# Two indirect stores in flight instead of a whole routing step: a metaformer block with routed experts on one core

## The chip, the cores and the metric

The kernel runs on one core of a Trainium2 chip. The metric is the device time of one execution in microseconds. The kernel before the change took 1154.57 us (median of three runs, 1152.88 to 1155.44).

## What is computed

The input is an image batch of shape (2, 256, 56, 56), so 6272 tokens of 256 channels. A neighbourhood attention (window 7 x 7, 8 heads, with a relative position bias) with its projection is added to the input. Then each token is normalised and goes to two of eight experts:

```python
xf = x.reshape(-1, D)
gate_logits = xf @ Wg + bg
top_w, top_i = jax.lax.top_k(gate_logits, TOP_K)      # TOP_K = 2
top_w = jax.nn.softmax(top_w, axis=-1)
w_dense = jnp.sum(jax.nn.one_hot(top_i, E, dtype=xf.dtype) * top_w[..., None], axis=1)
for e in range(E):                                    # E = 8
    h = jax.nn.gelu(xf @ W1[e] + b1[e], approximate=False)   # 256 -> 1024
    out = out + w_dense[:, e:e + 1] * (h @ W2[e] + b2[e])    # 1024 -> 256
```

The reference computes every expert for every token. The kernel computes only the two that were chosen, which is what the weights leave over.

## The kernel before

The program has three parts, one after the other: the projections of the attention, the attention itself, and `routed_experts`, which the change is in. Every engine has its own instruction stream, written out by hand, and the streams meet at semaphores. A DMA adds 16 to its semaphore when it has landed.

`routed_experts` has two stages. The **routing** goes over the 49 groups of 128 tokens in 14 steps (`SIZES`: 1, 2, eleven times 4, and 2 groups). In each step SP loads the attention's rows and the input's rows, PE turns and projects the attention, DVE adds it to the input and takes the statistics, ACT normalises (`xn`), PE turns the result and computes the gate's logits. DVE picks the two best experts (`choose`, line 1680 and after) and, with a prefix sum that PE makes by matmul (`rank`), the row in the memory buffer `slots` where each choice goes (`place`, up to line 1715, which raises `row_ok`). ACT and DVE write the token's high and low half, its number and its logits into a row of 273 words in `xs` (`high_half` at line 1499, `low_half` at line 1720). `xs` is a ring of six steps (`XS_RING`).

GpSimd (POOL in the profile) then stores the rows. A step of four groups has eight stores, two for each group, as each token goes to two experts. Each store is an indirect DMA of 128 rows whose places stand in `slot` (line 1571). All stores of a step are issued one behind the other with no wait between them, and add to the semaphore of the step's place in the ring, `sent[s]`. Whoever needs the rows, or the ring's place again, waits for those semaphores: ACT in `high_half` and DVE in `choose` for the stores of six steps before, SP before it loads the first tiles of the experts (for the stores of the first five steps, lines 1238 and after) and before it loads tile 8 (`EARLY`, for all stores, lines 1273 and after), and DVE before the first results of the experts (line 1917 and after), whose buffer `y_f` lies over two places of the ring.

The **expert stage** goes over 49 tiles of 256 rows. SP loads a tile (`load`, the first eight tiles at line 1220, the later ones by a transposing DMA at line 1223, four tiles ahead), PE multiplies it up (line 1393) and down (line 1407), ACT applies the gelu (line 1551), DVE splits the result into halves (line 1882) and writes the expert's result to `y_f` (line 1899, `take_y`). `y_f` has four places, so `take_y(n)` waits until the scatters of tile n - 4 have landed. POOL computes the gate weights (`weigh`, lines 1580 to 1589), multiplies the result by them (line 1603) and adds it to the output with two indirect DMAs (`scatter`, line 1595), the first of which waits until those of the tile before have landed (line 1607). All this stands in POOL's stream behind the stores of the routing. SP also loads the experts' second weights in both stages (`load_w2`, line 1201).

Of the kernel before, what the change touches and what calls it, by code (L numbers as in the profile page):

```python
# [55 lines left out]
GPS, XS_RING = 4, 6  # L56
SIZES = [1, 2] + 11 * [GPS] + [2]
STEPS_C = len(SIZES)
# [4 lines left out]
LIST_STEP, EARLY = 4, 8  # L63
# [555 lines left out]
def token_rows(t, i):  # L619

    at = sum(SIZES[:i])
    return t[at * 128:(at + SIZES[i]) * 128, :].rearrange("(g p) c -> p g c", p=128)
# [371 lines left out]
def routed_experts(nc, x, attn, w2, b1, b2, ident16, out, slots_dram, spare, carry, w1s, w2s, keep, op):  # L994

    with ExitStack() as c:
        def sb(name, shape, dt):
            return c.enter_context(nc.sbuf_tensor(name, shape, dt))

        def sem(name):  # L1000
            return c.enter_context(nc.semaphore(name))
# [5 lines left out]
        xs = sb("c_xs", [128, XS_RING, GPS, ROW], I32)  # L1007
# [11 lines left out]
        slot = sb("c_slot", [128, XS_RING, 2 * GPS], I32)  # L1019
# [51 lines left out]
        pos_ok = sem("c_pos_ok")  # L1071
        row_ok = sem("c_row_ok")
        st_x1 = [sem(f"c_st_x1{i}") for i in range(2)]
        sent = [sem(f"c_sent{i}") for i in range(XS_RING)]
        w2_ld = [sem(f"c_w2_ld{i}") for i in range(2)]
        w2_hi = sem("c_w2_hi")
        w2_free = sem("c_w2_free")
# [3 lines left out]
        def groups(i):  # L1081
            return SIZES[i]
# [1 line left out]
        def begin(i):  # L1084
            return sum(SIZES[:i])

        def sent_before(i):

            return 16 * sum(2 * groups(j) for j in range(i % XS_RING, i, XS_RING))

        def sent_through(i, s):

            return 16 * sum(2 * groups(j) for j in range(s, i + 1, XS_RING))

        def w2_part(n, p, e):
            s = p % 2
# [90 lines left out]
        with nc.Block() as block:  # L1187

            @block.sync
            def _(sp):  # L1190
                def load_a(i):
                    sp.dma_start(a_sb[:, i % 2, 0:groups(i)], token_rows(attn, i)).then_inc(a_in[i % 2], 16)

                def load_x(i):
                    sp.dma_start(x_sb[:, i % 2, 0:groups(i)], token_rows(x, i)).then_inc(x_in[i % 2], 16)

                def load_w2(p):
                    if p >= 2:
                        sp.wait_ge(w2_free, p - 1)
                    e = sp.value_load(w2_order[0:1, p // 2:p // 2 + 1], min_val=0, max_val=E - 1)  # L1200
                    sp.dma_start(w_in[:, p % 2], w2[:, bass.ds(e, 1), (p % 2) * WCH:(p % 2 + 1) * WCH
                                                    ].rearrange("p a n -> p (a n)")).then_inc(w2_ld[p % 2], 16)
# [29 lines left out]
                for i in range(STEPS_C):  # L1232
                    sp.wait_ge(add_ok, i + 1)
                    sp.dma_start(token_rows(out, i), x1[:, i % 2, 0:groups(i)]).then_inc(st_x1[i % 2], 16)
                    if i == STEPS_C - 2:
                        sp.wait_ge(list_ok, 1)
                        for s in range(LIST_STEP + 1):
                            sp.wait_ge(sent[s], sent_through(LIST_STEP, s))
                        sp.wait_ge(a_tr, STEPS_C)
                        for j in range(U):  # L1240
                            load(j)
                    if i + 2 < STEPS_C:
                        load_x(i + 2)
                    if i + 4 < STEPS_C:
                        sp.wait_ge(a_tr, i + 3)
                        load_a(i + 4)
                    if i == STEPS_C - IN_ROUTING - 2:
                        sp.wait_ge(order_ok, 1)
                        for p in range(2):
                            load_w2(p)  # L1250
                    if i:
                        for p in parts[i - 1]:
                            load_w2(p + 2)
                    if i == 1:
                        sp.dma_start(keep["b1"][:, :], b1).then_inc(keep_in, 16)
                        sp.dma_start(keep["id"][:, :], ident16).then_inc(keep_in, 16)
                        sp.dma_start(out[TOKENS:TOKENS + ST, :], x[0:ST, :]).then_inc(out_in, 16)
# [11 lines left out]
                for n in range(U, NT):  # L1269
                    if n == EARLY:  # L1270
                        sp.wait_ge(list_ok, 2)
                        for s in range(XS_RING):
                            sp.wait_ge(sent[s], sent_through(STEPS_C - 1, s))
                        sp.wait_ge(pad_in, 16 * E)
                    if n == LOOPED:
                        sp.wait_ge(spare_in, 16 * (SPARE // ST))
                        sp.wait_ge(halves_ok, 2)
                    load(n)
                    for p in parts_of_tile[n - U]:
                        if p + 2 < 2 * E:  # L1280
                            load_w2(p + 2)
                    if n == U:
                        sp.wait_ge(pad_ok, 1)
                    for e in range(3 * (n - U), min(3 * (n - U) + 3, E)):
                        row = sp.value_load(pad_no[0:1, e:e + 1], min_val=0, max_val=ROWS - HT)
                        sp.dma_start(slots_dram[bass.ds(row, HT), :], spare[0:HT, :]).then_inc(pad_in, 16)
                    if EARLY <= n < EARLY + SPARE // ST:
                        row = E * CAP + (n - EARLY) * ST
                        sp.dma_start(slots_dram[row:row + ST, :], spare).then_inc(spare_in, 16)
                    if LOOPED <= n < LOOPED + 2:  # L1290
                        load_w1(PAIR0 + n - LOOPED)
                    if NT - 3 <= n < NT - 1:
                        load_w1(PAIR0 + 2 + n - NT + 3)
# [180 lines left out]
            def _(act):  # L1474
# [19 lines left out]
                def high_half(i):  # L1494
                    n = groups(i)
                    if i >= XS_RING:
                        act.wait_ge(sent[i % XS_RING], sent_before(i))
                    act.wait_ge(xn_ok, i + 1)
                    act.copy(xs16[:, i % XS_RING, 0:n, 0:C], xn[:, i % 2, 0:n]).then_inc(hi_ok, 1)

# [63 lines left out]
            def _(pool):  # L1564
                def send_rows(i):

                    pool.wait_ge(lo_ok, i + 1)
                    pool.wait_ge(row_ok, i + 1)
                    s = i % XS_RING
                    for b in range(2 * groups(i)):  # L1570
                        pool.indirect_dma_start(out=slots_dram, out_offset=bass.IndirectOffsetOnAxis(  # L1571
                            ap=slot[:, s, b:b + 1], axis=0), in_=xs[:, s, b // 2, :], in_offset=None).then_inc(sent[s], 16)

                for i in range(STEPS_C):
                    send_rows(i)
# [67 lines left out]
            def _(dve):  # L1643
                count = [0]

                def link(ins):

                    ins.then_inc(own, 1)
                    count[0] += 1
                    dve.wait_ge(own, count[0])  # L1650
# [29 lines left out]
                def choose(i):  # L1680

                    r, s, n = i % XS_RING, i % 2, groups(i)
                    if i == 0:
                        dve.wait_ge(k_in, 80)
                        link(dve.tensor_copy(carry[:, :], base))
                    dve.wait_ge(g_ok, i + 1)
                    if i >= XS_RING:
                        dve.wait_ge(sent[r], sent_before(i))
                    lg, top = xs_f[:, r, 0:n, TAIL + 1:TAIL + 1 + E], xs_f[:, r, 0:n, TAIL + 1 + E:ROW]
                    if n < GPS:  # L1690
                        dve.memset(hot[:, s, 2 * n, :], 0.0)
                    link(dve.tensor_tensor(lg, ps_g[:, 0:n * E].rearrange("p (g e) -> p g e", g=n),
                                           b_g[:, :].rearrange("p (a e) -> p a e", a=1).to_broadcast([128, n, E]), ALU.add))
                    for g in range(n):
                        last = dve.max(top[:, g, :], lg[:, g, :])
                    link(last)
                    for g in range(n):
                        last = dve.max_index(top_i[:, g, :], top[:, g, :], lg[:, g, :])
                    link(last)
                    dve.tensor_tensor(hot[:, s, 0:2 * n, :].rearrange("p (g k) e -> p g k e", k=2),  # L1700
                                      iota.rearrange("p (a b e) -> p a b e", a=1, b=1).to_broadcast([128, n, 2, E]),
                                      top_i[:, 0:n, 0:2].rearrange("p g (k a) -> p g k a", a=1).to_broadcast([128, n, 2, E]),
                                      ALU.is_equal).then_inc(hot_ok, 1)
# [210 lines left out]
                split(0, 4, HC)  # L1914
                for p in parts_of_tile[0]:
                    low_w2(p)
                for s in range(2, 4):
                    dve.wait_ge(sent[s], sent_through(STEPS_C - 1, s))
                dve.wait_ge(b2_in, 16)
                for n in range(NT):  # L1920
                    if n + 1 < NT:
# [152 lines left out]
```

## Time and profile before

| | before |
|---|---|
| timed runs, median (range) | 1154.57 us (1152.88 to 1155.44) |
| profiled execution, span | 1203.5 us |
| PE busy | 1081.0 us, 90% of the span |
| ACT busy | 748.2 us, 62% |
| DVE busy | 734.4 us, 61% |
| POOL busy | 722.9 us, 60% |
| routing stores (line 1571) | 98, from 461.9 us to 634.0 us |

The profile is of one execution. Its span, from the first to the last instruction, is the only time that is on record for it. Engines are named PE (TensorE), DVE (VectorE), ACT (ScalarE), POOL (GpSimd) and SP (SyncE); a "q" behind a name (SPq, POOLq) is the engine's sequencer, which waits and issues. A line such as `slots<-c_xs,c_slot` names what an instruction writes and reads. A number in brackets behind an instruction is the idle time of its engine just before it, with what ended it; "issue" means that nothing which the profile shows was waited for. PE's ends are modelled. The busy time of POOL in an indirect DMA is that of the instruction; the transfer follows it.

### The profile page before, as it was taken

To read this page: it belongs to the slowest core of one execution; us is meant where nothing else is said; L and a number is where in the kernel's file an instruction comes from. 1 tells how busy PE (TensorE), PEld (TensorE's weight loads), DVE (VectorE), ACT (ScalarE), POOL (GpSimd) and SP (SyncE) were. 2 spreads that over 40 slices of the span, in tenths; PEclk is the share of its full clock that TensorE was granted. 3 is DMA by queue.
4 is the path that set the end of the run, shared out by engine and by line. 5 is a ranking of instruction groups with operands and counts; after the bars stand their busy time and mean duration, and the time that the engine had idled before them with its cause. 6 is when DMAs were issued, how large, how long until landed. Compare 5 with 4: busy or idle time off the path is not lost. (4 is left out here: it accounts for less than half of the span.)

```text
span 1203.5 us, 36681 instructions
## 1 busy us (share of the span) xinstructions
PE 1081.0 (90%) x11665; PEld 947.0 (79%) x11665; DVE 734.4 (61%) x2676; ACT 748.2 (62%) x1776; POOL 722.9 (60%) x782
## 2 busy tenths in 40 slices
PE   4898879998999979777669999999999999999995
PEld 2666669898989968666557888888888888888985
DVE  7887878899889856555646754444444444444341
ACT  3666578898889855334357655555555555555862
POOL 6323356676666633655656766666666666666574
PEclk9999989999989989777769999999999999999998
DMA  6889898787878747666746745433343444353423
GB/s 178 245 245 268 235 250 206 197 204 193 201 183 207 193 108 240 222 196 210 211 153 179 164 66 74 57 52 55 52 56 56 56 50 52 52 122 56 113 33 36
DMA packets 199420, 172.22 MB, mean 143 GB/s; under 512 B 74990, under 2 KB 189470, under 8 KB 198886
## 3 DMA queue, kind: packets, MB, share of 16 engines
q1 hardware_dynamic: 158198, 127.79, 40.0%
q0 software_dynamic: 21984, 31.18, 14.9%
q10 hardware_dynamic: 19104, 11.52, 4.5%
q8 instruction: 77, 1.26, 0.4%
q14 instruction: 57, 0.47, 0.1%
HBM read 94.61 MB, written 63.58 MB: 131 GB/s over the span
## 5 line engine op out<-in xcount | busy, mean ns | idle before, releaser
L1551 ACT ACTIVATE c_xn<-ce_ps,keep_b 128x256 f16<-128x256 f32 x392 | 201.7, 515 | 216.6 <-PE ce_ps L1393 216.3
L1407 PE MATMUL ce_ps<-w2s,c_xn 128*128 x1696 | 282.1, 272 | 0.0
L1882 DVE TENSOR_TENSOR c_x<-c_xt,c_xn 128x256 f16<-128x256 f32 x424 | 183.1, 435 | 161.0 <-ACT c_xt L1551 137.2
L984 POOL TENSOR_TENSOR b_p<-b_s,b_p 128x392 f16<-128x392 f32 x196 | 178.9, 933 | 97.4 <-DVE b_p L871 85.0
L1407 PE MATMUL ce_ps<-w2s,c_x 128*128 x848 | 231.1, 273 | 0.0
L1393 PE MATMUL ce_ps<-o_a_attn,w1s 128*128 128x256 f16 x1968 | 222.2, 273 | 1.9 <-DVE c_x L1882 1.9
L1393 PEld LDWEIGHTS ce_ps<-o_a_attn,w1s 128*128 x1968 | 185.3, 98 | 32.1 <-issue 2.7
L1551 ACT ACTIVATE c_xt<-ce_ps,keep_b 128x256 f32<-128x256 f32 x392 | 204.1, 521 | 0.0
L1407 PEld LDWEIGHTS ce_ps<-w2s,c_xn 128*128 128x128 f16 x1696 | 164.1, 98 | 22.0 <-issue 0.2
L1595 POOL DMA_INDIRECT out<-c_xs,o_a_attn x90 | 146.8, 1632 | 49.2 <-issue 19.9
L930 ACT ACTIVATE b_s<-b_s,b_neg_max 128x196 f32<-128x196 f32 x392 | 159.0, 459 | 0.3 <-DVE b_neg_max L852 0.2
L1571 POOL DMA_INDIRECT slots<-c_xs,c_slot x98 | 100.9, 1030 | 96.3 <-DVE c_slot L1715 70.4
L852 DVE CUSTOM_DVE_ANT_1 b_s<-b_ps_s,bias 128x196 f32<-128x196 f32 x392 | 130.8, 358 | 25.3 <-PE b_ps_s L777 22.2
L961 ACT COPY b_pt<-b_ps_p 98x512 int32<-98x512 int32 x196 | 114.5, 584 | 34.8 <-PE b_ps_p L791 26.4
L791 PE MATMUL b_ps_p<-h_ident,b_p 128*128 128x128 f16 x1568 | 123.7, 223 | 1.2 <-POOL b_p L984 1.0
L777 PE MATMUL b_ps_s<-h_k,h_q 128*128 128x196 f16 (+1 forms) x784 | 116.8, 274 | 7.3 <-PEq L773 3.1
L1603 POOL TENSOR_SCALAR c_xs<-c_xs,e_gate 128x256 f32<-128x256 f32 x102 | 100.6, 1000 | 37.5 <-DVE c_xs L1899 35.4
L809 PE MATMUL b_ps_o<-h_v,b_pt 98*128 98x66 f16 (+1 forms) x2352 | 107.0, 195 | 16.1 <-PEq L802 16.0
L791 PEld LDWEIGHTS b_ps_p<-h_ident,b_p 128*128 128x128 f16 x1568 | 106.9, 100 | 2.5 <-POOL b_p L984 1.2
L809 PEld LDWEIGHTS b_ps_o<-h_v,b_pt 98*128 98x128 f16 x2352 | 93.2, 99 | 17.9 <-issue 17.9
L1899 DVE SCALAR_TENSOR_TENSOR c_xs<-ce_ps,o_x 128x512 f32<-128x512 f32 x49 | 33.9, 691 | 109.2 <-PE ce_ps L1407 100.2
L1407 PEld LDWEIGHTS ce_ps<-w2s,c_x 128*128 128x128 f16 x848 | 82.9, 98 | 9.1
(195 smaller groups left out, 1771.3 us busy)
## 6 DMA issues: line engine op xcount, KB each, us to landing
h_v<-v_rows SPq DMA_DIRECT2D x196, 99.5 KB
a_w_in<-in_w SPq DMA_DIRECT2D x16, 512.0 KB, 4.6
c_w_in<-in_w SPq DMA_DIRECT2D x16, 512.0 KB
v_rows<-h_v_sb SPq DMA_DIRECT2D x14, 455.0 KB, 7.7
a_x<-in_x SPq DMA_DIRECT2D x14, 448.0 KB, 6.1
qk_hi<-h_o_hi SPq DMA_DIRECT2D x14, 448.0 KB, 5.2
qk_lo<-h_o_lo SPq DMA_DIRECT2D x14, 448.0 KB, 7.4
attn<-o_a_attn ACTq DMA_DIRECT2D x192, 32.0 KB, 5.1
```

What stands on the lines that cost most here:

```text
L777: mm = pe.matmul(ps_s[:, j % 4, u * KEYS:(u + 1) * KEYS], q[0:rows, s, hp].rearrange("p h (q t) -> p t (h q)", t=COLS)[:, t, :], k[0:rows, ...
L791: last = pe.transpose(ps_p[:, j % 2, m * LANES:(m + 1) * LANES], p16[:, j % RING, half * K2 + u * KEYS + n * CK:][:, 0:128], id_b[:, :])
L809: last = pe.matmul(ps_o[:, n % 2, hp * PVW:hp * PVW + width], pt_sb[:, j % 4, 4 * u + 2 * half + m, :], v_st[:, t, m, at:at + width], star ...
L852: dve.tensor_tensor_reduce(out=s_sb[:, j % RING, u * KEYS:(u + 1) * KEYS].rearrange("p (r w) -> p r w", w=KCOL), in0=ps_s[:, j % 4, u * KE ...
L930: act.activation(p, p, ACT.Exp, bias=neg_max[:, j % RING, u:u + 1], scale=-1.0).then_inc(p_ok, 1)
L961: act.copy(pt_sb[:, ev % 4, :, :].rearrange("p m q -> p (m q)").bitcast(I32), ps_p[0:CK, ev % 2, :].bitcast(I32)).then_inc(pt_ok, 1)
L984: pool.tensor_tensor(p16[:, m % RING, K2:2 * K2], s_sb[:, m % RING, :], p16[:, m % RING, 0:K2], ALU.subtract).then_inc(lo_ok, 1)
L1393: mm = pe.matmul(ps_h[:, hc % 4, 0:ST], w1s[:, bass.ds(e, 1), w, a:a + 128].rearrange("p a n -> p (a n)"), rows_of_tile(m, 2 * p + k), sta ...
L1407: mm = pe.matmul(ps_y[:, s, h * C:(h + 1) * C], g[:, s, hc, h * 128:(h + 1) * 128], w2s[:, bass.ds(experts[h], 1), w, a:a + C].rearrange(" ...
L1551: last = act.activation(dst, ps_h[:, hc % 4, 0:ST], ACT.Gelu, bias=b1_sb[:, bass.ds(e * HC + hc, 1)], scale=1.0 / WSCALE)
L1595: pool.indirect_dma_start(out=out, out_offset=bass.IndirectOffsetOnAxis(ap=at_token, axis=0), in_=y_f[:, n % 4, h, :], in_offset=None, com ...
L1882: dve.tensor_tensor(g_lo[:, s, hc, :], gf[:, hc % 4, :], g_hi[:, s, hc, :], ALU.subtract).then_inc(gs_ok, 1)
```

## The change

The stores of all steps share two semaphores, in turn. Before each store but the first two, POOL waits until the semaphore of this turn has reached what all stores before on it add up to, so until the store two ahead in the queue has landed. Every other wait for stores is written for the two semaphores: each waits for all stores up to a step.

```diff
-        sent = [sem(f"c_sent{i}") for i in range(XS_RING)]
+        sent = [sem(f"c_sent{b}") for b in range(2)]
...
-        def sent_before(i):
-
-            return 16 * sum(2 * groups(j) for j in range(i % XS_RING, i, XS_RING))
-
-        def sent_through(i, s):
-
-            return 16 * sum(2 * groups(j) for j in range(s, i + 1, XS_RING))
+        def sent_through(i):
+
+            return 16 * sum(groups(j) for j in range(i + 1))
...
                     if i == STEPS_C - 2:
                         sp.wait_ge(list_ok, 1)
-                        for s in range(LIST_STEP + 1):
-                            sp.wait_ge(sent[s], sent_through(LIST_STEP, s))
+                        for b in range(2):
+                            sp.wait_ge(sent[b], sent_through(LIST_STEP))
...
                     if n == EARLY:
                         sp.wait_ge(list_ok, 2)
-                        for s in range(XS_RING):
-                            sp.wait_ge(sent[s], sent_through(STEPS_C - 1, s))
+                        for b in range(2):
+                            sp.wait_ge(sent[b], sent_through(STEPS_C - 1))
...
                     if i >= XS_RING:
-                        act.wait_ge(sent[i % XS_RING], sent_before(i))
+                        for b in range(2):
+                            act.wait_ge(sent[b], sent_through(i - XS_RING))
...
                     for b in range(2 * groups(i)):
+                        if i or b >= 2:
+                            pool.wait_ge(sent[b % 2], sent_through(i - 1) + 16 * (b // 2))
                         pool.indirect_dma_start(out=slots_dram, out_offset=bass.IndirectOffsetOnAxis(
-                            ap=slot[:, s, b:b + 1], axis=0), in_=xs[:, s, b // 2, :], in_offset=None).then_inc(sent[s], 16)
+                            ap=slot[:, s, b:b + 1], axis=0), in_=xs[:, s, b // 2, :], in_offset=None).then_inc(sent[b % 2], 16)
...
                     if i >= XS_RING:
-                        dve.wait_ge(sent[r], sent_before(i))
+                        for b in range(2):
+                            dve.wait_ge(sent[b], sent_through(i - XS_RING))
...
-                for s in range(2, 4):
-                    dve.wait_ge(sent[s], sent_through(STEPS_C - 1, s))
+                for b in range(2):
+                    dve.wait_ge(sent[b], sent_through(STEPS_C - 5))
```

## Rows read from the trace of the kernel before

**Rows 1.** The page: span, and busy time (share) and instructions of each engine.
```profile
span 1203.5 us, 36681 instructions
PE 1081.0 (90%) x11665; PEld 947.0 (79%) x11665; DVE 734.4 (61%) x2676; ACT 748.2 (62%) x1776; POOL 722.9 (60%) x782
```

**Rows 2.** The chain that ended last: start us, us, what.
```profile
31 pieces in order of time: start us, us, what
1169.42 0.15 issue
```

**Rows 3.** Windows: busy us of each engine, granted clock, DMA share, GB/s.
```profile
core 0: us, PE busy (x) PEld busy (x) DVE busy (x) ACT busy (x) POOL busy (x), PEclk, DMA share, GB/s
529.00:542.50 13.50, 9.73 (x62) 8.10 (x61) 7.52 (x36) 5.25 (x8) 8.01 (x8) 0.87 0.64 201
542.50:556.00 13.50, 10.83 (x61) 9.40 (x61) 7.67 (x38) 5.24 (x8) 8.18 (x8) 0.75 0.82 272
645.00:677.00 32.00, 30.70 (x290) 26.94 (x289) 24.17 (x54) 22.89 (x52) 23.69 (x22) 1.00 0.72 173
```

**Rows 4.** Waits of POOL, 455 to 680 us: total us, times, longest.
```profile
POOL slots L1571 <- DVE c_slot L1715: 70.4, 13, 25.0
POOL slots L1571 <- issue: 25.9, 85, 0.3
```

**Rows 5.** Timeline of POOL: start us, us, instruction, idle before it.
```profile
544.40 0.97 POOL L1571 DMA_INDIRECT slots<-c_xs,c_slot  x1 [3.24 <-DVE c_slot L1715]
545.68 0.97 POOL L1571 DMA_INDIRECT slots<-c_xs,c_slot  x1 [0.30 <-issue]
...
553.74 0.97 POOL L1571 DMA_INDIRECT slots<-c_xs,c_slot  x1 [0.30 <-issue]
557.93 0.97 POOL L1571 DMA_INDIRECT slots<-c_xs,c_slot  x1 [3.22 <-DVE c_slot L1715]
...
567.26 0.97 POOL L1571 DMA_INDIRECT slots<-c_xs,c_slot  x1 [0.30 <-issue]
```

**Rows 6.** DMA packets, 568 to 570 us: GB/s in 40 slices; queue, packets, MB, share.
```profile
GB/s 0 0 0 0 0 0 0 0 0 0 0 0 0 0 0 0 612 349 349 349 349 437 262 88 0 0 0 0 0 0 0 0 0 0 0 0 0 0 0 0
q0 software_dynamic: 51, 0.14, 19.1%
```

**Rows 7.** DMA queues, windows 544.4:546.6, 546.6:549, 549:550.1, 550.1:553.1, 553.1:556.7, in this order.
```profile
q0 software_dynamic: 48, 0.14, 20.2%
...
q1 hardware_dynamic: 101, 0.41, 80.3%
...
q0 software_dynamic: 48, 0.14, 33.3%
...
q0 software_dynamic: 51, 0.15, 12.6%
...
q0 software_dynamic: 237, 0.69, 49.2%
```

**Rows 8.** The chain that ended last: POOL's indirect DMA behind a wait.
```profile
1179.58 0.02 POOLq L1607
1179.60 0.73 issue
1180.33 1.60 POOL out L1595
```

**Rows 9.** DMA issues: queue, form, count, median us from issue to landing.
```profile
slots<-c_xs,c_slot POOLq DMA_INDIRECT x98
out<-c_xs,o_a_attn POOLq DMA_INDIRECT x90, 3.9
out<-c_xs,e_token POOLq DMA_INDIRECT x16, 4.3
```

**Rows 10.** Timeline of POOL, from the last store to the first tile.
```profile
632.89 1.16 POOL L1571 DMA_INDIRECT slots<-c_xs,c_slot  x1 [0.30 <-issue]
634.39 0.19 POOL L1580 TENSOR_TENSOR e_ex<-e_gap 128x2 f32<-128x2 f32 x1 [0.18 <-POOLq L1626]
645.68 2.45 POOL L1603 TENSOR_SCALAR c_xs<-c_xs,e_gate 128x256 f32<-128x256 f32 x2 [2.52 <-DVE c_xs L1899]
650.89 1.58 POOL L1595 DMA_INDIRECT out<-c_xs,e_token  x1 [0.30 <-issue]
```

**Rows 11.** Timeline of DVE: its fifth expert result.
```profile
688.83 0.69 DVE L1899 SCALAR_TENSOR_TENSOR c_xs<-ce_ps,o_x 128x512 f32<-128x512 f32 x1
```

**Rows 12.** Timeline of POOL: its idle time within a later tile.
```profile
742.55 1.94 POOL L1603 TENSOR_SCALAR c_xs<-c_xs,e_gate 128x256 f32<-128x256 f32 x2 [0.81 <-DVE c_xs L1899]
...
749.84 0.20 POOL L1580 TENSOR_TENSOR e_ex<-e_gap 128x2 f32<-128x2 f32 x1 [1.55 <-DVE e_gap L1875]
753.05 1.94 POOL L1603 TENSOR_SCALAR c_xs<-c_xs,e_gate 128x256 f32<-128x256 f32 x2 [0.79 <-DVE c_xs L1899]
```

**Rows 13.** Timeline of SP: the load of tile 8.
```profile
670.27 1.37 SPq L1223 DMA_TRANSPOSE o_a_attn<-slots  x1
```

**Rows 14.** Waits of all engines, 593 to 603 us.
```profile
ACT c_xt L1504 <- remote: 9.7, 1, 9.7
```

**Rows 15.** Windows of 2 us in the same stretch.
```profile
594.00:596.00 2.00, 0.00 (x0) 0.00 (x0) 1.27 (x5) 0.00 (x0) 1.39 (x3) 1.00 1.02 335
598.00:600.00 2.00, 0.00 (x0) 0.00 (x0) 0.18 (x2) 0.00 (x0) 1.59 (x2) 0.50 0.87 218
```

**Rows 16.** Waits of all engines, 455 to 660 us.
```profile
ACT c_xt L1504 <- remote: 43.2, 7, 9.7
```

## The prediction

> **What bounds the kernel now.** The page is read first. The span is 1203.5 us, 48.9 us (4.2%) over the median of the timed runs, 1154.57 us; no view says which stage the profiled execution was slower in. PE is the busiest engine with 90%, POOL is at 60% [rows 1]. The chain that ended last does not help here: its 31 pieces begin at 1169.42 us [rows 2], and the stage that the change touches is over by 634 us. So that stage is read by itself, with the table of windows. Between 529 and 556 us it runs one step of four groups in about 13.5 us, and no engine is full: PE 9.7 to 10.8 of 13.5 us, POOL 8.0 to 8.2, DVE 7.5 to 7.7. DMA is busy for 0.64 to 0.82 of the time. After 645 us PE is at 30.7 of 32 us: the expert stage is bound by PE [rows 3]. The question is thus whether POOL, which is not the bound, becomes late enough to hold PE.
>
> POOL's waits say how much room it has. Before its stores it waited 70.4 us for `slot` (DVE L1715), 13 times. 25.0 us of that is the one wait for the first step, so the other 12 waits hold 45.4 us, 3.8 us a step. The 85 waits named "issue" are the fixed gap of 0.30 us between two stores [rows 4]. In the step that begins at 544.40 us the eight stores start 1.28 us apart (0.97 us each and the gap), the last ends at 554.71, and POOL then idles 3.22 us until the next step's positions are there, at 557.93 [rows 5].
>
> **The change part by part.** *The wait between stores.* The view of DMA issues gives no landing time for these stores, so it is bounded from packets. A store alone: the one that starts at 567.26 us moves its data from 568.80 to 569.20, the slices with traffic in the window 568 to 570 [rows 6]; it has landed about 2.1 us after its start. Beside other transfers it takes longer. A store is 48 packets of the software queue: the eight of the step at 544.40 move 384 packets in the five windows of [rows 7] (48, none, 48, 51, 237). The first has landed by 546.6, the second only by 550.1, the third by 553.1; the other five land in the 3.6 us after that, 0.72 us each.
>
> A POOL that was blocked pays a restart: at 1179.60 us 0.73 us of issue stand between a wait that passed and the indirect DMA behind it [rows 8]; with the wait instruction it is 0.75 us. For a store whose wait is over early enough the gap stays 0.30 us.
>
> Alone, then, a store starts 2.1 + 0.75 = 2.85 us after the one two ahead, where it now starts 2.55 us after it: 0.3 us a pair, 0.9 us for a step. Under traffic I redo the step at 544.40, keeping the times at which the queue could serve. Stores one and two start as now. The third waits for the first (546.55 + 0.75 = 547.3) and still lands at 553.1, because the traffic held it and not its own start. The fourth waits for the second: 550.85, and lands behind the third at 553.8. The fifth starts at 553.1 + 0.75 = 553.85 and lands 2.1 us later, the sixth at 555.1, the seventh at 556.7, the eighth at 558.0. It ends at 559.0, 4.3 us later than now. 3.22 us of that fall into POOL's idle time, and the next step's first store starts 1.4 us late (559.3).
>
> Over the routing: 84 of the 98 stores stand in eleven steps like this one (with 2 and 4 in front and 4 behind). If no step wins anything back, POOL is 12 x 1.4 = 17 us late at the end. If the idle time could be used in full, it is 96 x 0.54 - 45.4 = 6 us late. The lower bound is all stores alone (12 x 0.9 = 11 us, all of it in the idle time: 0 us late). The upper bound is every store landing like the nearest rows that do have a time, POOL's indirect DMAs of the expert stage with 3.9 us [rows 9]: a pair then takes 4.65 us for 2.55, 1.05 us more a store, 96 x 1.05 - 45.4 = 55 us late. I take 15 us, near the step that was worked out, and keep 0 and 55.
>
> *Who waits for a late POOL.* Behind the stores on POOL's queue stand the gates and the scatters of the expert stage. POOL comes to the gates at 634.39 us, and idles 2.52 us before the first weighting at 645.68, because it waits for DVE's first expert result [rows 10]. DVE needs POOL back only when it writes `y_f` for the fifth time: the ring has four places, and the wait is for the first tile's two scatters. The second of these starts at 650.89 [rows 10] and lands 4.3 us later [rows 9], at 655.2; DVE's fifth result starts at 688.83 [rows 11]. That is 33.6 us of room, 36 with the idle 2.5. 15 us of delay fit; POOL then wins them back, for it idles 1.55 + 0.79 us in a tile of 10.5 us [rows 12]. On SP, load(8) waits until every store has landed. It is issued at 670.27 [rows 13], and the last store starts at 632.89 [rows 10], so some 32 us of room again; behind it SP still has the w2 loads, and the tile that it fetches is multiplied some 40 us later, four tiles on. The waits for the stores of six steps back (`high_half` on ACT, `choose` on DVE) have about four steps of 13.5 us of room.
>
> *The waits on the other engines.* ACT and DVE get one wait more in each of eight steps: 16 waits of 0.02 us, the length of a passed one [rows 8], 0.3 us if nothing covers them; SP has fewer waits. DVE's wait ahead of the expert results names the stores through step 9, which are issued four steps, some 50 us, before the last ones.
>
> The sum is 0 us on the span of 1203.5, and so 1154.6 us for the timed runs: I forecast 1155 us, with its own range 1152 to 1158.
>
> One rule of the Trainium skill bears on the landing times. The trace shows that from 546.6 to 549.0 us the hardware queue moved 101 packets and the software queue none, though a store was due [rows 7]. The Trainium skill, DMA: Bandwidth & Descriptors, section Queues, rings and completion order, says that each DMA engine goes round its queue rows packet by packet. By that rule a store beside one busy queue would need at most twice its own 0.4 us of packets, about 2.5 us from start to landing, a pair 3.3 us, and the routing would end less than 10 us late: 1155 us as well. In that window the trace does not bear it out.
>
> **The rivals.** *POOL falls behind faster than it can hide (slower).* The place is DVE's wait for the fifth `y_f`, the price is each microsecond of lateness over 36. It decides when the stores cost on average more than (45.4 + 36) / 96 = 0.85 us each, that is, when they land 3.5 us after their start (2.55 + 2 x 0.85 = 4.25, less 0.75). For it: 3.9 us in the nearest rows, and the second and third store of the worked step took 4.4 and 6.1 us; also the 48.9 us by which the timed runs are shorter. Were 25 of them in the routing, 1.8 us a step, POOL's idle time would halve and 12 x 1.8 = 22 us would be added to the lateness. Against it: five of eight stores of that step were served in a lull, and lateness moves stores into lulls. With 55 us late it costs 19 us, 1174; with the shorter steps as well, 41 us, 1196.
>
> *The loads get the engines (faster).* Fewer stores in flight leave the hardware queue more. In 593 to 603 us ACT waited 9.7 us for `xt` with a releaser that the view calls remote [rows 14], while DMA was at 0.87 to 1.02 [rows 15] and PE did nothing. If the transfers are what held PE, up to 8 us go: 1147. Against it: that wait is there in seven steps, 43.2 us in all [rows 16], also where DMA is at 0.64, and no row names a transfer as what routing waited for.
>
> *The wait does nothing.* If the stores of the timed runs land within 1.8 us of their start, each wait passes before POOL comes to it: 1154.6, not to be told from the forecast by its time, only by the gaps.
>
> **How the numbers follow.** Forecast (no change, the empty wait included) 0.52; POOL too late 0.40; loads faster 0.08. A measurement of this kernel can tell about 0.2% (2.3 us) from no change. Faster by more than that 0.08, within it 0.52, slower 0.40. The range goes down to 1151, half of the faster case, and up to 1180, which leaves out the upper part of the slower case.
>
> **What would show it.** Right: POOL's gap before every second or third store grows to between 0.5 and 3 us, the first store of a step starts 0 to 3 us after its positions, the last store ends between 640 and 660 us; DVE's fifth `y_f` has no wait for POOL's DMA, and the expert stage begins where it does now. Wrong: DVE or SP waits for a DMA of POOL near tile 4 or load(8) and PE stands still there; or ACT and DVE wait for stores inside the routing (the ring is full); or the wait of 9.7 us at 593 has gone and the expert stage starts earlier.

## The result, and the profile after

The changed kernel takes 1221.35 us (median of 4 runs, 1218.51 to 1230.66), the kernel before 1153.72 (1151.69 to 1155.44) beside it: 1.0594 times as long, 95% interval 1.0560 to 1.0629. The forecast was 1155, its upper end 1180.

The profile of after is that of its slowest timed run (1230.66 us, a span of 1228.7), and the execution behind [rows 1 to 16] was 48.9 us longer than the timed runs, so from here on after is compared with a second profile of the same kernel before, taken for the experiments, which has a span of 1153.1 us.

The page of after, its span and busy times (compare [rows 1]):

```profile
span 1228.7 us, 36678 instructions
PE 1068.3 (87%) x11665; PEld 933.8 (76%) x11665; DVE 735.0 (60%) x2676; ACT 748.9 (61%) x1776; POOL 724.1 (59%) x782
```

And the second profile of before:

```profile
span 1153.1 us, 36681 instructions
PE 1058.2 (92%) x11665; PEld 929.0 (81%) x11665; DVE 734.9 (64%) x2676; ACT 747.2 (65%) x1776; POOL 723.3 (63%) x782
```

DVE, ACT and POOL are busy for the same time to within 2 us and PE for 10 us more, while the span is 75.6 us longer: most of it is waiting. Where, the view of one line says. It lists every instruction of that line, what its engine waited for and who waited for it. First the store in the second profile of before:

```profile
L1571 POOL DMA_INDIRECT slots<-c_xs,c_slot x98: 965/969/1854, 464.7 to 601.8; - x98
its engine sat idle before it (us, times) until:
  DVE c_slot L1715: 34.6, 9
  issue: 26.8, 88
  DVE c_xs L1720: 0.3, 1
who waited for it (us, times):
...
DMA to landing us min/median/max: 2.8/5.1/8.9
```

The same line in after:

```profile
L1570 POOL DMA_INDIRECT slots<-c_xs,c_slot x98: 964/971/1987, 466.9 to 692.2; - x98
its engine sat idle before it (us, times) until:
  DMA slots<-c_xs,c_slot: 114.6, 70
  DVE c_slot L1715: 24.7, 1
  issue: 8.8, 27
who waited for it (us, times):
  POOL slots L1570: 114.6, 70
  ACT c_xs L1496: 37.2, 4
  DVE c_x L1882: 16.7, 1
  DVE c_hot L1691: 8.6, 1
...
DMA to landing us min/median/max: 2.5/4.1/7.3
```

The landing line covers only the stores whose landing the trace holds: 32 of 98 in this profile of before, 49 in after.

Three things are to be seen. From the first store's start to the last one's it took 137.1 us before and 225.3 after: 1.41 and 2.32 us a store (97 gaps), and the last store is 88 us late, counted from the first. Before, no engine's instruction waited for a store; after, POOL itself waits 70 times, and ACT and DVE wait too. And of the 34.6 us that POOL waited for `slot` in the second profile of before, 24.7 is the wait for the first step (the length that after shows); the other eight waits hold 9.9 us. In [rows 4] the other twelve held 45.4.

Where the end was lost is read off milestones: the first expert matmul, and DVE's results of the first and the fifth tile. Timeline of PE and DVE, second profile of before:

```profile
570.65 1.67 PE L1393 MATMUL ce_ps<-c_at,w1s 128*128 128x256 f16 x7
...
593.77 0.68 DVE L1899 SCALAR_TENSOR_TENSOR c_xs<-ce_ps,o_x 128x512 f32<-128x512 f32 x1
...
637.97 0.69 DVE L1899 SCALAR_TENSOR_TENSOR c_xs<-ce_ps,o_x 128x512 f32<-128x512 f32 x1
```

And in after (the fifth answers to [rows 11]):

```profile
594.67 1.67 PE L1389 MATMUL ce_ps<-c_at,w1s 128*128 128x256 f16 x7
...
646.86 0.68 DVE L1899 SCALAR_TENSOR_TENSOR c_xs<-ce_ps,o_x 128x512 f32<-128x512 f32 x1
...
703.27 1.23 DVE L1726 SCALAR_TENSOR_TENSOR w2s<-c_w_in,w2s 128x1024 f32 x1 [14.52 <-ACT w2s L1506]
...
711.47 0.69 DVE L1899 SCALAR_TENSOR_TENSOR c_xs<-ce_ps,o_x 128x512 f32<-128x512 f32 x1 [4.41 <-DMA out<-c_xs,e_token]
```

The first expert matmul comes 24.0 us later, the first `y_f` is 53.1 late, the fifth 73.5, and of the 75.6 only 2 are left for the tiles behind it. So there are three places. The first is the ring of six inside the routing: ACT waits 37.2 us at `high_half`, DVE 8.6 us in the `choose` of the last step, and the last four casts of `slot` follow the one before by 15 to 20 us each. The second is DVE's wait ahead of the expert results, for the stores through step 9. It holds DVE for 16.7 us, and PE stands still behind it, since the halves that PE multiplies next come from DVE. DVE's timeline, and a row of PE's waits from 500 to 760 us (total us, times, longest; the longest is this one):

```profile
634.10 1.43 DVE L1882 TENSOR_TENSOR c_x<-c_xt,c_xn 128x256 f16<-128x256 f32 x4 [16.68 <-DMA slots<-c_xs,c_slot]
```

```profile
PE ce_ps L1389 <- DVE c_x L1882: 43.5, 5, 19.1
```

The third is the fifth `y_f`, where two waits follow each other in DVE's queue, for a late piece of w2 and for the first tile's scatter.

Windows of after over the stretches between these milestones (columns as in [rows 3]):

```profile
455.00:570.70 115.70, 97.94 (x678) 82.74 (x676) 79.85 (x369) 58.78 (x92) 40.66 (x40) 0.91 0.72 228
570.70:594.70 24.00, 11.12 (x71) 10.05 (x72) 12.59 (x57) 8.54 (x14) 13.60 (x14) 0.50 0.38 123
594.70:647.00 52.30, 25.02 (x171) 19.35 (x172) 16.64 (x50) 19.12 (x41) 26.27 (x26) 0.67 0.41 135
```

In the second and third row PE is busy for less than half of the time. No engine is full, and the DMA engines are busy for 0.4 of it: the waits named above are for single transfers to land.

### The profile page after: what moved, and what is told of

Its sections match the earlier page's. It is cut to its first block and busy times, and to the rows that moved or that the text cites. A ratio compares the mean times of both kernels' runs of the same rounds, so it can differ in the third digit from the quotient of the medians.

```text
span 1228.7 us, 36678 instructions
## 1 busy us (share of the span) xinstructions
PE 1068.3 (87%) x11665; PEld 933.8 (76%) x11665; DVE 735.0 (60%) x2676; ACT 748.9 (61%) x1776; POOL 724.1 (59%) x782
## 5 line engine op out<-in xcount | busy, mean ns | idle before, releaser
L1570 POOL DMA_INDIRECT slots<-c_xs,c_slot x98 | 103.0, 1051 | 148.0 <-DMA slots<-c_xs,c_slot 114.6
L1594 POOL DMA_INDIRECT out<-c_xs,o_a_attn x90 | 149.5, 1662 | 50.3 <-issue 21.4
L777 PE MATMUL b_ps_s<-h_k,h_q 128*128 128x196 f16 (+1 forms) x784 | 114.6, 270 | 7.6 <-issue 2.8
L1389 PE MATMUL ce_ps<-c_at,w1s 128*128 128x256 f16 x384 | 53.2, 307 | 43.5 <-DVE c_x L1882 43.5
```

The source lines that it names most:

```text
L777: mm = pe.matmul(ps_s[:, j % 4, u * KEYS:(u + 1) * KEYS], q[0:rows, s, hp].rearrange("p h (q t) -> p t (h q)", t=COLS)[:, t, :], k[0:rows, ...
L1389: mm = pe.matmul(ps_h[:, hc % 4, 0:ST], w1s[:, bass.ds(e, 1), w, a:a + 128].rearrange("p a n -> p (a n)"), rows_of_tile(m, 2 * p + k), sta ...
L1594: pool.indirect_dma_start(out=out, out_offset=bass.IndirectOffsetOnAxis(ap=at_token, axis=0), in_=y_f[:, n % 4, h, :], in_offset=None, com ...
```

## The experiments

Theory A: lateness of GpSimd adds up, store by store, by landing time plus restart over the number in flight, and once 10 to 20 us of it are hidden, the rest is lost. The others were a slowdown of the steps by many stores in flight (B), and a cost of the waits as instructions (C).

**The kernel before, profiled once more.** No edit.

> The kernel before, unchanged, for a second profile. In the profile of the changed kernel the first undisturbed steps of four groups follow each other by 8.1 to 8.7 us (481.21, 489.33, 497.45, 505.93, 514.67 us), in the first profile of the kernel before by 13.4 us. Theory A (the long steps belong to that one profiled execution, not to the kernel): here the steps follow each other by 8 to 9.5 us, the span is 1150 to 1160 us, and POOL, with 10.2 us of stores to a step, is already late at the end of the routing, by 15 to 30 us. Theory B (eight stores in flight slow the steps themselves, and the change makes the steps faster but loses more elsewhere): the steps take 13 us again and the span is near 1203 us. Time in any case 1152 to 1156 us.

1151.44 us, ratio 0.9986 [0.9958, 1.0013], span 1153.1. The pace of a step is read from DVE's casts of `slot`. First profile of before:

```profile
489.61 0.17 DVE L1715 CAST c_slot<-c_row_f 128x8 int32<-128x8 f32 x1
502.98 0.17 DVE L1715 CAST c_slot<-c_row_f 128x8 int32<-128x8 f32 x1
516.39 0.17 DVE L1715 CAST c_slot<-c_row_f 128x8 int32<-128x8 f32 x1
```

Second profile of before:

```profile
487.17 0.17 DVE L1715 CAST c_slot<-c_row_f 128x8 int32<-128x8 f32 x1
495.29 0.17 DVE L1715 CAST c_slot<-c_row_f 128x8 int32<-128x8 f32 x1
503.77 0.17 DVE L1715 CAST c_slot<-c_row_f 128x8 int32<-128x8 f32 x1
```

These steps take 8.1 and 8.5 us, the later ones 7.9 to 10.4, not 13.4, with the same stores in flight: B falls. Eight stores at 1.28 us are 10.2 us, as much as the longest of these steps: POOL is behind DVE from the fourth step on and issues without a pause (the last positions are there at 577.86 us, the last store starts at 601.80). The 43.2 us of "remote" waits of [rows 16] are not in the second profile.

**Eight, four and three in flight.** In the kernel before, stores go round WINDOW semaphores, and each waits for the one WINDOW ahead (the other waits for stores are written for these semaphores, as in after):

```
+ k = 2 * begin(i) + b
+ if k >= WINDOW:
+     pool.wait_ge(sent[k % WINDOW], 16 * (k // WINDOW))
  pool.indirect_dma_start(...).then_inc(sent[k % WINDOW], 16)
```

> As the changed kernel, but with eight semaphores in turn: a store waits for the one eight ahead. Theory A (the loss is the landing time that a window of two lays bare): the longest landing seen is 6.7 us, five stores at 1.28 us, so no wait holds POOL, and the time is that of the kernel before, 1152 to 1157 us. Theory C (the loss comes from the waits as such, one more on POOL in front of each store, or from ring and tiles waiting for one count over all stores instead of one per step): still slower, 1190 to 1220 us.

> As the changed kernel, but a store waits for the one four ahead. Theory A: a store may start every (landing + 0.75) / 4 us; with a mean landing of 3.4 to 3.6 us that is 1.05 to 1.1 us, under the 1.28 us that a store takes anyway; only in bursts (6 us) it is 1.7. The time is 1152 to 1160 us. Theory C: 1190 to 1220 us.

> As the changed kernel, but a store waits for the one three ahead. Theory A: (3.4 + 0.75) / 3 = 1.4 us a store for 1.28, some 0.15 to 0.4 us more over 95 stores, 15 to 40 us of lateness for POOL, of which most is still hidden: 1154 to 1185 us, much nearer to the kernel before than to the changed one. Theory C: 1190 to 1220 us.

Measured: 1155.6 us (1.0023 [1.0000, 1.0046]), 1167.6 (1.0124 [1.0078, 1.0171]) and 1189.3 (1.0320 [1.0247, 1.0393]). With eight, POOL's waits for landings are two of 0.6 us together: the wait as an instruction costs nothing that can be told from noise (0.23%, interval 0 to 0.46%), where C expected 1190 us and more, and C falls. With four and three the time is above the range expected of A (upper ends 1160 and 1185). The view of the store's line shows why, here with four in flight:

```profile
  DMA slots<-c_xs,c_slot: 29.4, 21
...
  DVE c_x L1884: 9.0, 1
...
DMA to landing us min/median/max: 2.7/5.2/8.1
```

Here DVE's 9.0 us are the wait ahead of the expert results. The median landing is 5.2 us (of the 25 stores whose landing the trace holds). With a restart of 0.3 to 0.8 us (measured below, with one in flight) that is 5.5 to 6.0, more than four starts 1.28 us apart (5.1).

**Less traffic beside the stores.** Of the other queue's transfers in the routing, most of the loads and of the x1 stores are cut, in after and in before; both kernels then leave out most rows and compute on stale data:

```
- sp.dma_start(a_sb[:, i % 2, 0:groups(i)], token_rows(attn, i))...
+ m = groups(i) if i < 4 else 1
+ sp.dma_start(a_sb[:, i % 2, 0:m], token_rows(attn, i)[:, 0:m])...
  (the same for x; x1 is stored for one group in every step)
```

> The changed kernel (two in flight) with the transfers of the routing's other queue cut: from step 4 on the loads of x and of the attention bring one group of four, and x1 is stored for one group of four in every step, so most rows are computed from stale data. Theory A (a store's landing is stretched by the other queue's traffic): in the changed kernel the stores that start in 455 to 550 us land after 5.6 us in the median with that queue at 65% of the engines' time, those in 570 to 620 after 2.7 to 2.8 with it at 25 to 27%; with the traffic cut nearly all land after about 2.8, a store takes (2.8 + 0.75) / 2 = 1.8 us, 98 take 176 to 190 us instead of 226, the last store is some 40 to 50 us late instead of 88, and as three in flight lost 36.5 us with 49.7 us of lateness, the time is 1180 to 1200. Rival B (the landing time is the store's own: receipt and restart, whatever else runs): 98 stores still take 215 to 230 us and the time is 1210 to 1225.

> The same cut of the other queue's transfers in the kernel before, from step 4 on one group of four of x and of the attention is loaded, and x1 is stored for one group of four; the control of the run with two in flight. Both theories: its stores already run nearly back to back (137 us for 98, 1.41 us each, of which 1.05 busy), so the cut brings little: 130 to 137 us of stores and 1145 to 1155. If it is faster by more, that much of the other run's gain is not the landing's.

Two in flight: 1200.5 us (1.0393 [1.0343, 1.0443]). The control: 1153.3 (1.0004 [0.9980, 1.0028]), its stores 138.3 us. Queue rows of 455 to 550 us, first of after, then with the traffic cut:

```profile
q1 hardware_dynamic: 17977, 18.98, 65.5%
```

```profile
q1 hardware_dynamic: 6867, 7.59, 28.2%
```

And POOL's wait with the traffic cut, which was 114.6 in after:

```profile
  DMA slots<-c_xs,c_slot: 76.5, 65
```

A store now takes 198.7 / 97 = 2.05 us instead of 2.32: traffic stretches the landing, and 21 us of time go with it. The control shows the same without any wait between stores: its median landing is 3.3 us, where the second profile of before has 5.1. The gain is less than expected (176 to 190 us of stores; 198.7 measured), and the time is 0.5 us above the range. The larger part of the loss, 48 us, is still there. How much of that is a store's own landing and restart is not shown, as the cut leaves the other queue at 28.2%.

**Two in flight in one half.** Eight semaphores in turn; the window is a function of the store's number.

```
- m = k - WINDOW
+ m = k - (2 if k < 49 else WINDOW)      # the other run: WINDOW if k < 49 else 2
  if m >= 0: pool.wait_ge(sent[m % WINDOW], 16 * (m // WINDOW + 1))
```

> Eight semaphores in turn; the first 49 stores wait for the one two ahead, the other 49 for the one eight ahead (which cost nothing). Theory A (GpSimd has no slack in the routing, so lateness adds up from the first step and is carried to the end): in the changed kernel store 49 starts 122.8 us after the first, in the kernel before 72.0, so it is about 51 us late; the second half goes at 1.28 to 1.41 a store and gives back 0 to 6, the last store is 45 to 51 late, and the time that of three in flight (49.7 late, 36.5 lost): 1180 to 1195. Rival B (my prediction's reading: GpSimd idles behind the steps, so that the early part hides): the lateness is made up by the last store and the time is 1153 to 1160. Rival C (the ring of six full in the steps from the ninth on is what costs): with the stores late by 50 us at step 7 the ring is full for a step or two, 1160 to 1175.

> Eight semaphores in turn; the first 49 stores wait for the one eight ahead, the other 49 for the one two ahead. Theory A (lateness adds up wherever it arises): store 49 starts 72 us after the first as before; in the changed kernel the second half took 225.3 - 122.8 = 102.5 us, before 65.1, so the last store is about 37 us late, and by the line through four in flight (25.7 late, 14.9 lost) and three (49.7, 36.5) the time is about 1153 + 25 = 1170 to 1188. Rival B (the early part hides, the late part is what cost): the whole loss is here, 1205 to 1222. Rival C (the ring): the steps are nearly over when the stores get late, so the ring does not fill, 1155 to 1170.

1191.4 us (1.0341 [1.0285, 1.0396]) and 1181.5 (1.0249 [1.0200, 1.0297]). Both halves lose, as A has it; that the early part hides, as my prediction read it, falls. The two lose it at different places. First half, who waits for the store:

```profile
  ACT c_xs L1497: 32.2, 4
  DVE c_x L1885: 9.2, 1
```

Here the ring is full although the stores are free again: the steps end late (first expert matmul at 591.0 us, 20.3 late), the first `y_f` is 34.6 late, and the fifth costs nothing more. Last half, DVE's waits ahead of the fifth `y_f`:

```profile
656.34 1.23 DVE L1729 SCALAR_TENSOR_TENSOR w2s<-c_w_in,w2s 128x1024 f32 x1 [12.62 <-ACT w2s L1507]
...
664.37 0.69 DVE L1902 SCALAR_TENSOR_TENSOR c_xs<-ce_ps,o_x 128x512 f32<-128x512 f32 x1 [4.38 <-DMA out<-c_xs,e_token]
```

Here the routing ends on time (first expert matmul at 568.3), ACT waits for no store, and the loss is at the first and the fifth `y_f` (8.0 and 26.4 us late). The rival that blamed the ring alone expected 1155 to 1170 for this run, and falls too.

**The two waits at the fifth y_f.** One edit lets SP issue the last two pieces of w2 ahead of its wait for all stores; the other gives the first sixteen tiles eight places of `y_f`; the third run has both.

```
  if n == EARLY:
+     for p in parts_of_tile[n - U]: load_w2(p + 2)
      sp.wait_ge(list_ok, 2)
      for b in range(2): sp.wait_ge(sent[b], sent_through(STEPS_C - 1))
```

```
- y_f[:, n % 4]
+ y_at(n)    # n % 8 < 4: y_f, else over ring slots 4 and 5; from tile 16 on n % 4
- if n >= 4: dve.wait_ge(y_done, 32 * (n - 3))
+ if n == 4: (DVE waits for the stores through step STEPS_C - 3)
+ if n >= 8: dve.wait_ge(y_done, 32 * (n - 7 if n < 20 else n - 3))
```

> The changed kernel with one edit: SP issues the last two pieces of w2 ahead of its wait for all stores (in front of the ninth tile's load), not behind it. In the changed kernel they are issued at 698.5, ACT waits 15 us for them, VectorE 14.5 behind it in front of the fifth y_f. Theory A (two waits end side by side at the fifth y_f, this one at about 707 and that for the first tile's scatter, which GpSimd issues behind the last store, at 711): with one gone the other holds, y_f of the fifth tile still starts at about 711 and the time is 1214 to 1224. Rival B (SP's block alone makes the 20 us between the fourth and the fifth y_f): they come back, 1198 to 1208.

> The changed kernel with one edit: the first sixteen tiles have eight buffers of y_f instead of four (the four new ones lie over the ring slots of steps 10 and 11, whose stores the fifth y_f waits for, and the list of gaps has eleven places), so that the fifth y_f no longer waits for the first scatter. Theory A: the last piece of w2 holds it until about 707, 4 us back at most, 1212 to 1222. Rival B (the scatter behind the last store alone makes the 20 us): 1198 to 1208.

> Both edits together: the last two pieces of w2 ahead of SP's wait, and eight buffers of y_f for the first sixteen tiles. Theory A (two waits side by side at the fifth y_f, and 53 us that were lost ahead of the first y_f and stay lost): the fifth y_f starts 11 us behind the fourth, at about 692 instead of 711, and the time is 1198 to 1206. Rival B: what the better of the two alone brings. Rival C (the ninth tile's load, at 696 us behind the last store's landing, is the floor under all of it): no gain over the better of the two alone, 1212 to 1222.

1218.2 us (1.0544 [1.0504, 1.0584]), 1214.7 (1.0530 [1.0501, 1.0560]) and 1201.9 (1.0436 [1.0406, 1.0467]). Against 1221.35 that is 3, 7 and 19 us; the 3 us are not clear of noise (the intervals of 1.0544 and 1.0594 overlap), the 7 hardly. The fifth `y_f` in the three, each with what DVE waited for. w2 ahead:

```profile
702.00 0.69 DVE L1902 SCALAR_TENSOR_TENSOR c_xs<-ce_ps,o_x 128x512 f32<-128x512 f32 x1 [15.38 <-DMA out<-c_xs,e_token]
```

Eight places:

```profile
692.61 1.22 DVE L1733 SCALAR_TENSOR_TENSOR w2s<-c_w_in,w2s 128x1024 f32 x1 [10.29 <-ACT w2s L1513]
...
696.33 0.68 DVE L1909 SCALAR_TENSOR_TENSOR c_xs<-ce_ps,o_x 128x512 f32<-128x512 f32 x1
```

Both:

```profile
671.71 0.69 DVE L1912 SCALAR_TENSOR_TENSOR c_xs<-ce_ps,o_x 128x512 f32<-128x512 f32 x1 [0.39 <-PE ce_ps L1413]
682.65 0.69 DVE L1912 SCALAR_TENSOR_TENSOR c_xs<-ce_ps,o_x 128x512 f32<-128x512 f32 x1
```

With one wait gone the other grows: DVE's 4.41 us for the scatter in after become 15.38 when w2 is early. With both gone the fifth follows the fourth by 10.9 us, as before (637.97 - 627.04), and 19 of the lost 68 us are back. Alone, the scatter would hold the fifth `y_f` back by 15 us more than the usual distance of 10.9 (702.00 - 675.59 = 26.4, from the fourth), w2 by 11 (696.33 - 673.89 = 22.4). After itself has 31.1 (711.47 - 680.33), 4.7 more than with w2 early; its last store starts 11.9 us behind the fourth `y_f`, and 7.6 us with w2 early. So the 4.41 us in after's view were only what was left of the scatter's wait behind the other.

**One in flight.** WINDOW = 1.

> One store in flight: each waits for the one before it. What is told apart is whether a store lands sooner when no other store of its own queue flies beside it. Theory A (the landing is stretched by the other queue's traffic, not by the queue's own second store): about 3.0 us of landing and 0.75 of restart each, 98 x 3.7 = 365 us of stores, some 225 late, and as the last 20 to 40 us of lateness hide, 1320 to 1360. Rival B (two stores stretch each other; alone a store lands in the least time seen, 2.1): 98 x 2.8 = 275 us of stores, some 138 late, 1240 to 1280.

1343.8 us (1.1656 [1.1579, 1.1732]); POOL waits 96 times, 242.9 us:

```profile
  DMA slots<-c_xs,c_slot: 242.9, 96
...
DMA to landing us min/median/max: 2.4/2.6/6.8
```

347.7 / 97 = 3.58 us a store. A's range holds; B, which let a lone store land in its least time throughout, falls. Here the trace holds every landing: read store by store, the mean landing is 3.22 us, and the next store starts 0.28 us in the median after it (0.21 to 0.88; 16 of the 97 at 0.75 or more, the mean 0.36). A had 3.0 and 0.75, so its range was met by luck in part: its two terms miss in opposite directions. The routing is stretched in this run, so the stores stand beside less of the other queue's traffic (17.5% between 650 and 800 us); how much of the fall of the median from 4.1 to 2.6 us is this, and how much the missing second store, the runs don't separate.

**All runs side by side.** Late is the time from the first to the last store's start, less 137.1 us; lost is the median less that of the kernel before beside it.

| run | stores, us | late | lost |
|---|---|---|---|
| before, less traffic | 138.3 | 1 | 0 |
| eight in flight | 138.0 | 1 | 3 |
| four | 162.8 | 26 | 15 |
| two, last half | 183.4 | 46 | 29 |
| three | 186.8 | 50 | 37 |
| two, first half | 187.3 | 50 | 39 |
| two, less traffic | 198.7 | 62 | 48 |
| two, eight places of `y_f` | 216.8 | 80 | 62 |
| two, w2 ahead | 217.0 | 80 | 65 |
| two, both of these | 222.2 | 85 | 49 |
| two (after) | 225.3 | 88 | 68 (77 in the profiled execution) |
| one | 347.7 | 211 | 191 |

In every late row but one, some 10 to 20 us of lateness hide and the rest is lost. The number of stores in flight, the half in which they were held and the traffic beside them move the lateness. How much of it hides is set by the waits behind it: with both waits at the fifth `y_f` taken away, 36 of 85 us hide.

## Why the prediction was wrong

**POOL's idle time.** This step failed first. The prediction set 45.4 us of idle time [rows 4] and 3.22 us a step [rows 5] against the stores' extra cost. The second profile, whose span is that of the timed runs, has 9.9 us, because its steps take 8 to 10 us and not 13.5. This step alone turns the forecast: with 9.9 in place of 45.4 the prediction's own sum gives 96 x 0.54 - 9.9 = 42 us late, more than its 36 us of room and far more than the 16 us that there was (below). The prediction named the 48.9 us between profile and timed runs, and gave 25 of them to the routing within a rival; in the sum it used the cover in full. The step that was worked out stood in the same slower execution. Two slips are small beside this: eleven steps of eight stores are 88 of the 98, not 84, and the 45.4 us include 12 fixed gaps of 0.30 us that a late POOL cannot use.

**The extra cost of a store.** 0.54 us was taken, from one step worked; 2.32 - 1.41 = 0.91 was measured with what POOL's idle time still covered, about 1.0 without that cover (9.9 us over 97 stores), near the upper bound of 1.05 from POOL's scatters [rows 9]. The hand-worked step put five of its eight stores into a lull of the other queue. The line's view of after gives the landing that the first profile did not show: median and mean 4.1 us, above the 3.5 from which the prediction let the rival decide; the three later profiles with two in flight and the same routing have medians of 3.4 to 3.8 and means of 3.9 to 4.1. The restart was put at 0.75 us from one row [rows 8] and was too large: read store by store, after has 0.31 in the median and 0.49 in the mean where POOL had waited. The pace follows from the means, (4.13 + 0.49) / 2 = 2.31 against 2.32. The upper bound's 3.9 + 0.75 came near this pace by luck, with a landing too short and a restart too long. A lone store's 2.1 us, read from packets, was short too: no landing in these runs is under 2.4.

**Who waits.** The room at the fifth `y_f` was put at 33.6 us [rows 10, 11]. In the second profile of before the second scatter of the first tile starts at 618.05 and lands 4.0 us later in the median, at 622, and the fifth `y_f` is at 637.97: 16 us. "About four steps of 13.5 us of room" for `high_half` and `choose` failed as well: ACT waits 37.2 us there. DVE's wait ahead of the expert results was dismissed because its stores are issued some 50 us before the last ones; DVE waited 16.7 us for them. For load(8) the prediction had 32 us of room. In the second profile it is issued at 619.42 and the last store, started at 601.80, lands 5.1 us later in the median: 12.5 us. In after it is issued at 695.71, and SP has waited 23.2 us for the stores. The prediction named the w2 loads behind it; these, not the tile, were what DVE missed.

**The rival that came true.** "POOL falls behind faster than it can hide", at 0.40, had the mechanism, its place at the fifth `y_f` and the rows that spoke for it. Its price, 1174 or 1196, was too low: with 55 us late and 36 of room it laid the whole loss at one place. Redone with the measured 97 x 0.91 = 88 us late, less the 10 to 20 that hide, it is 68 to 78 us, 1222 to 1232; both figures come from the runs, so this checks the sum and forecasts nothing. The signs that the text listed as proof against it, the full ring and DVE and SP waiting for POOL's transfers near tile 4 and load(8), are all there. The faster rival, that loads profit, has nothing behind it: the control with the traffic cut ran at 1.0004.

**The rule that was weighed.** The prediction cited the Trainium skill, DMA: Bandwidth & Descriptors, section Queues, rings and completion order, and worked out from its rule that a store beside one busy queue would land in about 2.5 us. In after 2.5 us was the least and 4.1 the median: the trace does not bear out what was worked out. The same page of the Trainium skill, section Anatomy of one DMA, gives a fit of 2.0 us plus the bytes over 436 GB/s for GpSimd's path; that is an estimate of 2.3 us for the 139,776 bytes of a store, and the least landings of these runs, 2.4 to 2.8 us, are near it. With this estimate and the prediction's restart the stores would have taken 98 x (2.3 + 0.75) / 2 = 150 us, and not 225: beside the traffic of these runs it is a floor.

## What to carry to other kernels

In these runs a wait for the transfer N ahead was free only where landing plus restart was shorter than the time in which N transfers are issued; take the landing under the traffic of that very stage, and if the queue is already issued without pauses, count all of the excess as lateness. Idle time that is to hide something must come from an execution as long as the timed runs: where the profile is some per cent longer, profile again before reading cover from it. When a lateness reaches several consumers, look at every wait behind the first one in each queue, since here taking away one of two that end side by side brought almost nothing (3 and 7 us alone, 19 together).

## What had not been expected of the hardware

The landing of an indirect store of 139,776 bytes took 2.4 to 8.9 us within these kernels. Its median, over the stores whose landing the traces hold, was higher with more stores in flight (2.6 us with one, 3.4 to 4.1 with two, 5.2 with four, 5.6 with eight), while the stores together went faster. The number is not all of it: the faster routing also puts more of the other queue's traffic beside each store, and with that traffic cut, the kernel before has 3.3 us in place of 5.1.

Where PE waits between steps, its clock is lower: in the window 570.7 to 594.7 of after the granted clock is 0.50, that is 1.2 GHz, with PE busy for 11.12 of 24 us, and in the same stretch of the second profile of before, where PE is busy for 20.02 of 23.3, it is near full:

```profile
570.70:594.00 23.30, 20.02 (x177) 16.55 (x178) 15.79 (x42) 17.06 (x40) 18.12 (x18) 0.96 0.78 252
```

An estimate bounds what this adds to the loss: for the same 11665 matmuls PE is busy for 10 us longer in after than in the second profile of before (1068.3 against 1058.2), and for 7 us longer with one in flight (1065.2), which lost 191 us. No run separates it further.
